# Distance attention: the last of each step's sixteen units gets its weights from VectorE's reciprocal and a square

## The chip, the cores and the metric

The kernel runs on 1 core of a Trainium2 chip. The metric is the device time of one execution in microseconds (us); before the change it is 2928.76 us in the median of 3 runs (2926.71 to 2939.1). Engines are named as in the profile: PE is TensorE, DVE is VectorE, ACT is ScalarE, POOL is GpSimd, SP is SyncE, which here only issues DMAs.

## What is computed

A chain of four blocks over x of 2048 tokens by 128 features: distance attention, a feed-forward with four-bit quantisation, causal attention with rotary embedding, and a small Fourier mixer, each with a layer norm ahead of it and a residual sum. The change lies in the first. Per head (16 heads, 64 features each for Q, K, V and the gate G):

```
d2 = q2[:, None] + k2[None, :] - 2.0 * (Q @ K.T)
D  = sqrt(maximum(d2, 0.0))
W  = power(EPS + D, -2)                      # EPS = 1e-4
W  = W / (EPS + sum(W, axis=-1))
H  = G * (W @ V)                             # then H @ W_out + b_out
```

So every weight is one over the square of EPS plus a distance. The kernel before gets it as exp(-2 ln(D + EPS)).

## The kernel before

All engines run their own queue in order and meet at semaphores. In the function distance_attention the work is cut into 32 steps (8 pairs of heads by 4 blocks of 512 queries). A step has 16 units (c = 0 to 15), one for 128 keys: a tile of 128 keys by 2 x 512 queries, for both heads of the pair, 128x1024 numbers. The weights of units lie in a ring of 24 slots, the scores in two slots of PSUM.

What each engine does for unit c of step s:

- PE (lines 336 to 451): distances(s, c), the four products that give -d2/2 of one unit (L418, L419), as soon as the clip two units before is done; then mix of the unit 19 places back (L434, weights times values, summed in PSUM over the 16 units of a step); then a small product of projections, norms, denominators or outputs at set places (pieces_of). Among these: NQ at c = 9 (needs DVE's square from c = 8), G at c = 11, the output product "O" (L373) at c = 13, which needs the gated rows that DVE writes at c = 12.
- DVE (L578): clip, maximum(-2 x score, 0), from PSUM into the unit's slot of the ring. After the clip of given c it does other work of 512 columns: key rows at c = 0, 1 and 3, denominator at c = 4, a reciprocal of 128x128 (L593) at c = 5, 6, 9 and 11, queries at 7, 8 and 10, the gate (L598, L601) at 12, the output sum at 14, values at 15.
- ACT (lines 453 to 473): per batch of 16 units four square roots over 4 units each (L463), a table load (L464), then by the spans (4, 4, 8) a logarithm (L471) and an exponential (L473) over each span, and a table load back (L459). The square roots wait for clips, the other operations only for ACT itself. The semaphore weighed counts units whose weights are ready.
- POOL (L494, L498): adds up the weights of a step's units into the denominators' sums, one unit at a time, once weighed covers it. Two units make the first addition, so there are fifteen: seven of c = 1 to 7, eight of c = 8 to 15.

A step on ACT is thus a batch that is one step older than the clips that run beside it: while PE and DVE make the scores of step s, ACT turns those of step s - 1 into weights, and PE mixes the units 19 places back. So the mix at c = 3 of a step is the first that needs the first exponential of the batch before; PE's queue stands there until it is done, and with it the scores of c = 4 and all that follow.

The mix and the sums wait for weighed at every fourth unit (PIECE = 4), PE before the mix of units 0, 4, 8 and 12, POOL before the addition that reads them.

Of the kernel before, what the change touches and what calls it, by code (L numbers as in the profile page):

```python
# [12 lines left out]
ALU = mybir.AluOpType  # L13
# [3 lines left out]
P = 128  # L17
# [5 lines left out]
QB = 512  # L23
# [77 lines left out]
def distance_attention(nc, ctx, x, xnT, pairs_in, pairs_out, table_in, k_store, fp4_in, fp4_out):  # L101
# [4 lines left out]
    def sb(name, shape, dt=F32):  # L106
        return ctx.enter_context(nc.sbuf_tensor(f"da_{name}", shape, dt))
# [4 lines left out]
    def sem(name):  # L112
        return ctx.enter_context(nc.semaphore(f"da_{name}"))

    EPS = 1e-4
    STEPS = PAIRS * BLOCKS
    UNITS = TILES
    TOTAL = STEPS * UNITS
    RING = 24
    LAG = 19  # L120
    BATCH = 16
    PIECE = 4
    SPANS = (4, 4, 8)

    head_w = sb("head_w", [P, 2, PW])
    table = sb("table", [P, PAIR_TABLE])
# [5 lines left out]
    weights = sb("weights", [P, RING, 2 * QB])  # L132
# [25 lines left out]
    rooted = sem("rooted")  # L158
    logged = sem("logged")
    weighed = sem("weighed")  # L160
# [13 lines left out]
    q_loaded = [sem("q_loaded0"), sem("q_loaded1")]  # L174
    rden_done = sem("rden_done")
    scaled_done = sem("scaled_done")
    fp4_loaded = sem("fp4_loaded")
    fp4_chain = sem("fp4_chain")
    fp4_stored = sem("fp4_stored")
# [4 lines left out]
    add_q, keep_q = table[:, 2 * P + 2:2 * P + 3], table[:, 2 * P + 3:2 * P + 4]  # L184
    K_STORES, K_LOADS, Q_MOVES, RDEN_PIECES = 8, 4, 8, 4
    INVERT_AT = (5, 6, 9, 11)
    FP4_PARTS = 10
    FP4_SHAPES = ((CHUNK, CHUNKS * E), (CHUNK, CHUNKS * E), (P, INNER))
    FP4_PLACE, FP4_LEVEL = RING - 4, RING - 1
# [27 lines left out]
    def bank_of(piece):  # L217
        return side_at[piece] % 2, side_at[piece] // 2

    @block.sync  # L220
    def _(sp):
# [83 lines left out]
        move_q_aux(0)  # L305
        sp.wait_ge(fp4_chain, FP4_PARTS * len(FP4_SHAPES))
        for n, (parts, width) in enumerate(FP4_SHAPES):
# [29 lines left out]
    def _(pe):  # L337
# [84 lines left out]
        def mix(u):  # L422
            t, c = divmod(u, UNITS)
            p, j = divmod(t, BLOCKS)
            if u % PIECE == 0:
                pe.wait_ge(weighed, u + PIECE)
            if c == 0 and t >= 2:
                pe.wait_ge(scaled_done, t - 1)
            if j == 0 and c % 4 == 0:
                bank, n = bank_of(("V", p, c // 4))  # L430
                pe.wait_ge(side_free[bank], n + 1)
            for half in range(2):
                rows = slice(half * DH, (half + 1) * DH)
                last = pe.matmul(mixed[rows, t % 2, :], values[:, p % 2, c, rows],  # L434
                                 weights[:, u % RING, half * QB:(half + 1) * QB],
                                 start=c == 0, stop=c == UNITS - 1)
            last.then_inc(mixing, 1)
# [16 lines left out]
    def _(act):  # L454
        act.wait_ge(primed, 1)
        spans = 0
        for b in range(TOTAL // BATCH):
# [7 lines left out]
            u = first  # L465
            for span in SPANS:
                w = weights[:, u % RING:u % RING + span, :]
# [7 lines left out]
    @block.gpsimd  # L475
    def _(pool):
        pool.memset(k_both[DH:P, 0, 1, :].bitcast(F32), 0.0)
        pool.memset(q_low[DH:P, :, 0, :].bitcast(F32), 0.0).then_inc(zeroed, 1)
        pool.wait_ge(zeroed, 1)
        pool.memset(k_both[0:DH, 1, 1, :].bitcast(F32), 0.0)  # L480
        pool.memset(q_low[0:DH, :, 1, :].bitcast(F32), 0.0).then_inc(zeroed, 1)
        pool.wait_ge(zeroed, 2)
        pool.memset(ones[:, :], 1.0)
        pool.memset(eps[:, :], EPS).then_inc(primed, 1)
        for u in range(TOTAL):
            t, c = divmod(u, UNITS)
            total = sums[:, t % 2, :]
            if u % PIECE == 0:
                pool.wait_ge(weighed, u + PIECE)
            if c == 1:  # L490
                if t >= 2:
                    bank, n = bank_of(("D", t - 2))
                    pool.wait_ge(side_full[bank], n + 1)
                pool.tensor_tensor(total, weights[:, (u - 1) % RING, :], weights[:, u % RING, :],  # L494
                                   ALU.add).then_inc(summed, 2)
            elif c >= 2:
                pool.wait_ge(summed, u)
                pool.tensor_tensor(total, total, weights[:, u % RING, :], ALU.add).then_inc(summed, 1)  # L498

    @block.vector  # L500
    def _(dve):
# [52 lines left out]
        def rank_four(piece, add, keep):  # L554
            nonlocal rounds
            rounds += 1
            out, free = wait_full(piece)
            dve.tensor_scalar(square[:, :].bitcast(F32R), out, add, None, ALU.add).then_inc(aux_rounded, 1)
            dve.wait_ge(aux_rounded, rounds)
            dve.scalar_tensor_tensor(aux[:, :], square[:, :], keep, out, ALU.mult,  # L560
                                     ALU.add).then_inc(free, 1)
# [9 lines left out]
        def clip(g):  # L571
            dve.wait_ge(scored, g + 1)
            if g == FP4_PLACE:
                dve.wait_ge(fp4_stored, 48)
            if g >= RING:
                dve.wait_ge(mixing, g - RING + 1)
                dve.wait_ge(summed, g - RING + 1)
            dve.tensor_scalar(weights[:, g % RING, :], scores[:, g % 2, :], -2.0, 0.0,  # L578
                              ALU.mult, ALU.max).then_inc(clipped, 1)

        def denominator(t):
            out, free = wait_full(("D", t))
# [27 lines left out]
        def quantise(k):  # L610

            n, part = divmod(k, FP4_PARTS)
            parts, width = FP4_SHAPES[n]
# [40 lines left out]
        for b in range(BLOCKS):  # L654
            keys_high(0, b)
            keys_rest(0, b)
            for _ in range(5):
                if quantised < FP4_PARTS * len(FP4_SHAPES):
                    quantise(quantised)
                    quantised += 1  # L660
            rank_four(("NK", 0, b), add_k, keep_k)
            for _ in range(3):
                if quantised < FP4_PARTS * len(FP4_SHAPES):
                    quantise(quantised)
# [5 lines left out]
        for s in range(STEPS + 2):  # L670
            p, j = divmod(s, BLOCKS)
            more_k, more_q = p + 1 < PAIRS, s + 1 < STEPS
            for c in range(UNITS):
                if s < STEPS:
                    clip(s * UNITS + c)
                if more_k:
                    if c == 0:
                        keys_high(p + 1, j)
                    if c == 1:
                        keys_rest(p + 1, j)  # L680
                    if c == 3:
                        rank_four(("NK", p + 1, j), add_k, keep_k)
                    if c == 15:
                        value(p + 1, j)
                if more_q:
                    if c == 7:
                        queries_high(s + 1)
                    if c == 8:
                        queries_rest(s + 1)
                    if c == 10:  # L690
                        rank_four(("NQ", s + 1), add_q, keep_q)
                if s >= 2:
                    if c == 4:
                        denominator(s - 2)
                    if c in INVERT_AT:
                        invert(s - 2, INVERT_AT.index(c))
                    if c == 12:
                        apply_gate(s - 2)
                    if c == 14:
                        add_out(s - 2)  # L700
# [1200 lines left out]
```

## Time and profile before

The profiled execution took 2925.83 us, its span from the first to the last instruction is 2924.1 us; the median of the three runs is 2928.76.

| | busy us | share of the span | instructions |
|---|---|---|---|
| PE | 2528.5 | 86% | 10104 |
| DVE | 1815.5 | 62% | 2560 |
| ACT | 1896.3 | 65% | 1277 |
| POOL | 1778.8 | 61% | 806 |

The first attention fills 77 to 1,625 us of the span. A share of busy time is a mean over stages: ACT's 65% are close to all of the time in the first attention and about a third in the rest. The mean granted clock of PE is 0.923 of full speed. In the timeline a row gives the start, the time to the end of the last instruction that it merges, the count (x), and in brackets the idle time of the engine before it with what ended it. Busy times of instructions that follow each other overlap a little: a clip of 1.22 us is followed by the next start 1.14 us after its own.

### The profile page before, as it was taken

What the parts mean: (1) busy time and instruction counts of PE and PEld (TensorE: products, weight loads), DVE (VectorE), ACT (ScalarE), POOL (GpSimd) and SP (SyncE); (2) the same over time, 40 slices, a digit from 0 to 9 for tenths busy, and PEclk for the clock granted to TensorE, in tenths of its full rate; (3) what the DMA queues carried; (4) which work ended last, traced back from release to release, by engine and by line L of the source; (5) the groups of instructions that cost most, each with busy time, mean ns of one, the idle gap of its engine ahead of it and who ended that gap; (6) DMA issues with size and microseconds to landing.
All of it is one profiled execution on the core that took longest, in us unless ns stands there. A gap on an engine that the chain in (4) does not pass through costs nothing. (4 is left out here: it accounts for less than half of the span.)

```text
span 2924.1 us, 28967 instructions
## 1 busy us (share of the span) xinstructions
PE 2528.5 (86%) x10104; PEld 1203.2 (41%) x10104; DVE 1815.5 (62%) x2560; ACT 1896.3 (65%) x1277; POOL 1778.8 (61%) x806
## 2 busy tenths in 40 slices
PE   3789999998999998998986547899999998989997
PEld 2434343433434343433332333444444444545443
DVE  6767676767767677766653754656555555546542
ACT  0699999999999999999998221233333333333333
POOL 0277777777777777777777232254546555545654
PEclk7899999999999999999998667899999999999998
DMA  4222121231221212212100012313122212212200
GB/s 137 53 48 67 35 78 36 46 81 35 64 51 39 77 35 49 71 40 67 23 12 1 8 54 55 70 33 72 41 53 50 55 39 55 50 43 46 54 12 19
DMA packets 86369, 143.01 MB, mean 49 GB/s; under 512 B 15170, under 2 KB 20802, under 8 KB 86098
## 3 DMA queue, kind: packets, MB, share of 16 engines
q1 hardware_dynamic: 86226, 141.17, 20.0%
q8 instruction: 81, 1.33, 0.2%
q14 instruction: 62, 0.51, 0.1%
HBM read 37.68 MB, written 27.28 MB: 22 GB/s over the span
## 5 line engine op out<-in xcount | busy, mean ns | idle before, releaser
L498 POOL TENSOR_TENSOR da_sums<-da_sums,da_weights 128x1024 f32<-128x1024 f32 x448 | 1069.3, 2387 | 171.4 <-ACT da_weights L473 134.4
L578 DVE TENSOR_SCALAR da_weights<-da_scores 128x1024 f32<-128x1024 f32 x512 | 624.6, 1220 | 371.9 <-PE da_scores L419 369.2
L1485 ACT ACTIVATE ca_weights<-ca_scores 128x512 f32<-128x512 f32 (+3 forms) x640 | 309.8, 532 | 672.6 <-PE ca_scores L1440 399.5
L1590 POOL TENSOR_TENSOR ca_sums<-ca_sums,ca_weights 128x1024 f32<-128x1024 f32 (+3 forms) x264 | 520.0, 1970 | 331.2 <-ACT ca_weights L1485 326.5
L434 PE MATMUL da_mixed<-da_weights,da_values 128*64 128x512 f32 x2048 | 593.9, 663 | 144.3 <-ACT da_weights L473 144.3
L418 PE MATMUL da_scores<-da_q_high,da_k_both 128*128 128x512 f32 x1024 | 517.7, 506 | 9.3 <-DMA da_q_low<-da_aux 5.7
L463 ACT ACTIVATE da_weights<-da_weights 128x4096 f32<-128x4096 f32 x128 | 456.4, 3614 | 102.2 <-DVE da_weights L578 101.9
L1640 DVE TENSOR_REDUCE ca_maxima<-ca_found 128x1 f32<-128x512 f32 (+3 forms) x640 | 368.3, 606 | 187.8 <-PE ca_found L1369 122.0
L471 ACT ACTIVATE da_weights<-da_weights,da_eps 128x4096 f32<-128x4096 f32 (+1 forms) x96 | 464.8, 4842 | 0.4
L473 ACT ACTIVATE da_weights<-da_weights 128x4096 f32<-128x4096 f32 (+1 forms) x96 | 457.0, 4760 | 9.1 <-ACT da_weights L471 0.4
L419 PE MATMUL da_scores<-da_q_low,da_k_both 128*128 128x512 f32 x1024 | 418.1, 408 | 0.0
L418 PEld LDWEIGHTS da_scores<-da_q_high,da_k_both 128*128 128x128 f32 x1024 | 201.0, 196 | 335.2 <-issue 274.0
L1455 PE MATMUL ca_mixed<-ca_weights,ca_values 128*64 128x512 f32 (+3 forms) x1280 | 307.2, 559 | 0.0
L1369 PE MATMUL ca_found<-ca_k_both,ca_q_high 128*128 128x512 f32 (+3 forms) x640 | 266.9, 473 | 17.3 <-DMA ca_q_high<-ca_top 14.9
L1438 PE MATMUL ca_scores<-ca_q_high,ca_k_both 128*128 128x512 f32 (+3 forms) x640 | 264.9, 414 | 12.3 <-DMA ca_q_low<-ca_aux 12.3
L434 PEld LDWEIGHTS da_mixed<-da_weights,da_values 128*64 128x64 f32 x2048 | 107.8, 142 | 347.7 <-issue 180.5
L494 POOL TENSOR_TENSOR da_sums<-da_weights 128x1024 f32<-128x1024 f32 x32 | 75.5, 2360 | 270.4 <-issue 173.3
L1440 PE MATMUL ca_scores<-ca_q_low,ca_k_both 128*128 128x512 f32 (+3 forms) x640 | 235.4, 368 | 0.0
L419 PEld LDWEIGHTS da_scores<-da_q_low,da_k_both 128*128 128x128 f32 x1024 | 203.2, 198 | 60.0 <-issue 35.4
L1344 PE MATMUL ca_side<-xnT,ca_head_w 128*128 128x512 f32 x256 | 147.2, 660 | 51.5 <-POOL ca_ones L1572 21.7
L1369 PEld LDWEIGHTS ca_found<-ca_k_both,ca_q_high 128*128 128x128 f32 x640 | 119.9, 198 | 167.7 <-DVE ca_maxima L1640 88.3
L1587 POOL TENSOR_TENSOR ca_sums<-ca_weights 128x1024 f32<-128x1024 f32 x24 | 57.1, 2378 | 175.0 <-ACT ca_weights L1485 163.0
(166 smaller groups left out, 2496.9 us busy)
## 6 DMA issues: line engine op xcount, KB each, us to landing
k_store<-da_top SPq DMA_DIRECT2D x128, 128.0 KB
da_k_both<-k_store SPq DMA_DIRECT2D x32, 512.0 KB
da_q_high<-da_top SPq DMA_DIRECT2D x128, 128.0 KB
ca_k_both<-ca_top SPq DMA_DIRECT2D x128, 128.0 KB, 2.3
ca_q_high<-ca_top SPq DMA_DIRECT2D x128, 128.0 KB, 2.3
k_store<-da_rest SPq DMA_DIRECT2D x64, 128.0 KB
da_q_low<-da_rest SPq DMA_DIRECT2D x64, 128.0 KB
ca_k_both<-ca_rest SPq DMA_DIRECT2D x64, 128.0 KB, 2.4
```

Source lines behind the costliest of these rows:

```text
L418: pe.matmul(out, k_both[:, half, 0, keys], q_high[:, s % 2, half, :], start=True, stop=False)
L419: last = pe.matmul(out, k_both[:, half, 1, keys], q_low[:, s % 2, half, :], start=False, stop=True)
L434: last = pe.matmul(mixed[rows, t % 2, :], values[:, p % 2, c, rows], weights[:, u % RING, half * QB:(half + 1) * QB], start=c == 0, stop=c ...
L463: act.activation(w, w, ACT.Sqrt).then_inc(rooted, PIECE)
L471: act.activation(w, w, ACT.Ln, bias=eps[:, 0:1]).then_inc(logged, 1)
L473: act.activation(w, w, ACT.Exp, scale=-2.0).then_inc(weighed, span)
L498: pool.tensor_tensor(total, total, weights[:, u % RING, :], ALU.add).then_inc(summed, 1)
L578: dve.tensor_scalar(weights[:, g % RING, :], scores[:, g % 2, :], -2.0, 0.0, ALU.mult, ALU.max).then_inc(clipped, 1)
L1369: last = pe.matmul(out[:, 0:many * P], q_high[:, t % SLOTS, h, i * P:(i + 1) * P], k_both[:, p % 2, h, 0, at * P:(at + many) * P], start=T ...
L1485: act.activation(weights[:, g % RING, h, c0:QB], scores[:, k % BANKS, c0:QB], ACT.Exp, scale=SCALE).then_inc(weighed, 1)
L1590: pool.tensor_tensor(total, total, new, ALU.add).then_inc(summed, 1)
L1640: dve.tensor_reduce(maxima[:, t % 2, h, i, at // 4:at // 4 + 1], found[:, n % FINDS, 0:many * P], AX.X, ALU.max).then_inc(found_free, 1)
```

## The change

The third span of a batch goes from 8 units to 7, so ACT's logarithm and exponential leave out the last unit of each step (is_divided). Its distances, which ACT has rooted as before, are turned into weights by DVE one step later, in place in the ring: at c = 7 an addition of EPS over the 128x1024 tile and, once that is done (raised), the first of eight reciprocals of 128x128; at c = 8 to 14 one reciprocal each; at c = 15 the product of the tile with itself (squared). In the order of DVE's queue this stands after the clip and the key or query work of the same c and ahead of the inversion, the gate and the output sum of that c. PE and POOL wait for squared before they read that unit; their waits for weighed now count 15 units a step.

```diff
-    SPANS = (4, 4, 8)
+    SPANS = (4, 4, 7)
...
+    DIVIDE_AT = 7
+    PARTS = 2 * QB // P
+    def is_divided(u):
+        return u % UNITS == UNITS - 1
+    def weighed_at(u):
+        return (UNITS - 1) * (u // UNITS) + min(u % UNITS + PIECE, UNITS - 1)
...
             if u % PIECE == 0:
-                pe.wait_ge(weighed, u + PIECE)
+                pe.wait_ge(weighed, weighed_at(u))
+            if is_divided(u):
+                pe.wait_ge(squared, t + 1)
...
             if u % PIECE == 0:
-                pool.wait_ge(weighed, u + PIECE)
+                pool.wait_ge(weighed, weighed_at(u))
+            if is_divided(u):
+                pool.wait_ge(squared, t + 1)
...
+        def divide(t, i):
+            w = weights[:, (t * UNITS + UNITS - 1) % RING, :]
+            if i == 0:
+                dve.wait_ge(rooted, (t + 1) * UNITS)
+                dve.tensor_scalar(w, w, EPS, None, ALU.add).then_inc(raised, 1)
+            if i < PARTS:
+                cols = slice(i * P, (i + 1) * P)
+                dve.wait_ge(raised, t + 1)
+                dve.reciprocal(w[:, cols], w[:, cols]).then_inc(divided, 1)
+            else:
+                dve.wait_ge(divided, PARTS * (t + 1))
+                dve.tensor_tensor(w, w, w, ALU.mult).then_inc(squared, 1)
...
+                if 1 <= s <= STEPS and c >= DIVIDE_AT:
+                    divide(s - 1, c - DIVIDE_AT)
                 if s >= 2:
                     if c == 4:
                         denominator(s - 2)
```

## Rows read from the trace of the kernel before

**Rows 1.** Busy time by stretch: us, then busy (count) per engine, PEclk, DMA share, GB/s
```profile
core 0: us, PE busy (x) PEld busy (x) DVE busy (x) ACT busy (x) POOL busy (x), PEclk, DMA share, GB/s
200.00:800.00 600.00, 552.68 (x2006) 236.68 (x2004) 432.16 (x474) 580.38 (x154) 454.25 (x191) 0.94 0.23 56
```

**Rows 2.** Waits of ACT, 200 to 1,480 us: total, times, longest
```profile
ACT da_weights L463 <- DVE da_weights L578: 34.0, 27, 1.9
```

**Rows 3.** Timeline of ACT, one step: start, us, instruction, count, idle before
```profile
820.70 3.62 ACT L473 ACTIVATE da_weights<-da_weights 128x4096 f32<-128x4096 f32 x1
...
859.46 3.62 ACT L463 ACTIVATE da_weights<-da_weights 128x4096 f32<-128x4096 f32 x1 [1.73 <-DVE da_weights L578]
...
868.20 3.62 ACT L473 ACTIVATE da_weights<-da_weights 128x4096 f32<-128x4096 f32 x1
...
879.03 7.12 ACT L471 ACTIVATE da_weights<-da_weights,da_eps 128x8192 f32<-128x8192 f32 x1
886.25 7.04 ACT L473 ACTIVATE da_weights<-da_weights 128x8192 f32<-128x8192 f32 x1
```

**Rows 4.** Timeline of PE, the same step
```profile
824.37 1.98 PE L434 MATMUL da_mixed<-da_weights,da_values 128*64 128x512 f32 x4 [3.51 <-ACT da_weights L473]
...
832.35 1.08 PE L434 MATMUL da_mixed<-da_weights,da_values 128*64 128x512 f32 x4
...
850.86 0.50 PE L418 MATMUL da_scores<-da_q_high,da_k_both 128*128 128x512 f32 x1
...
852.99 1.16 PE L373 MATMUL da_side<-da_head_o,da_scaled 128*128 128x128 f32 x8
```

**Rows 5.** Timeline of DVE, the same step, clips 7 to 15
```profile
837.57 1.23 DVE L578 TENSOR_SCALAR da_weights<-da_scores 128x1024 f32<-128x1024 f32 x1 [0.89 <-PE da_scores L419]
...
840.02 1.22 DVE L578 TENSOR_SCALAR da_weights<-da_scores 128x1024 f32<-128x1024 f32 x1
...
844.83 1.22 DVE L578 TENSOR_SCALAR da_weights<-da_scores 128x1024 f32<-128x1024 f32 x1 [0.29 <-PE da_scores L419]
...
849.96 1.22 DVE L578 TENSOR_SCALAR da_weights<-da_scores 128x1024 f32<-128x1024 f32 x1 [0.47 <-PE da_scores L419]
851.10 0.68 DVE L598 TENSOR_TENSOR da_scaled<-da_mixed,da_scaled 128x512 f32<-128x512 f32 x1
851.88 0.75 DVE L601 SCALAR_TENSOR_TENSOR da_scaled<-da_side,da_head_o,da_scaled 128x512 f32<-128x512 f32 x1
...
855.12 1.23 DVE L578 TENSOR_SCALAR da_weights<-da_scores 128x1024 f32<-128x1024 f32 x1 [1.35 <-PE da_scores L419]
...
858.14 1.23 DVE L578 TENSOR_SCALAR da_weights<-da_scores 128x1024 f32<-128x1024 f32 x1 [1.21 <-PE da_scores L419]
```

**Rows 6.** The reciprocal's line: duration in ns, shortest/median/longest
```profile
L593 DVE RECIPROCAL da_scaled<-da_scaled x128: 894/942/953, 174.8 to 1619.4; 128x128 f32<-128x128 f32 x128
```

**Rows 7.** Timeline of DVE at the stage's end, four reciprocals in a row
```profile
1579.12 3.39 DVE L593 RECIPROCAL da_scaled<-da_scaled 128x128 f32<-128x128 f32 x4
```

**Rows 8.** Groups of DVE by line and shape: count, busy us, mean ns, idle before
```profile
L1813 DVE TENSOR_TENSOR x<-x,bias_rows 128x2048 f32<-128x2048 f32 x2 | 4.6, 2293 | 2.8 <-PEq L63 2.8
...
L850 DVE TENSOR_SCALAR ff_offset<-ff_offset 128x704 bf16<-128x704 bf16 x8 | 2.7, 335 | 0.9 <-ACT ff_offset L921 0.9
```

**Rows 9.** Timeline of POOL, the same step
```profile
826.88 14.78 POOL L498 TENSOR_TENSOR da_sums<-da_sums,da_weights 128x1024 f32<-128x1024 f32 x6
845.86 19.72 POOL L498 TENSOR_TENSOR da_sums<-da_sums,da_weights 128x1024 f32<-128x1024 f32 x8 [4.20 <-ACT da_weights L473]
```

**Rows 10.** Timeline of DVE and POOL in the feed-forward
```profile
1661.66 0.88 DVE L844 TENSOR_TENSOR ff_level<-ff_hidden,ff_inverse 128x704 f32<-128x704 f32 x1
...
1677.73 1.38 POOL L908 TENSOR_TENSOR ff_hidden_q<-ff_level,ff_scale 128x704 f32<-128x704 f32 x1 [4.86 <-DVE ff_level L860]
1677.89 1.97 DVE L844 TENSOR_TENSOR ff_level<-ff_hidden,ff_inverse 128x704 f32<-128x704 f32 x1
```

**Rows 11.** Timeline of PE in the second attention
```profile
2169.59 1.12 PE L1344 MATMUL ca_side<-xnT,ca_head_w 128*128 128x512 f32 x2 [2.62 <-DVE ca_outputs L1652]
...
2572.07 2.07 PE L1344 MATMUL ca_side<-xnT,ca_head_w 128*128 128x512 f32 x2 [2.62 <-DVE ca_outputs L1652]
```

More of the change, by code:

```diff
@@ L176, in distance_attention @@
     scaled_done = sem("scaled_done")
+    raised = sem("raised")
+    divided = sem("divided")
+    squared = sem("squared")
     fp4_loaded = sem("fp4_loaded")
```

## Prediction

> **What bounds the kernel now.** The change lies in the first attention, which fills 77 to 1,625 us of the span, so everything is read there; the other stages run the same instructions as before.
>
> First view, busy time by stretch: between 200 and 800 us ACT is busy 580.4 of 600 us, PE 552.7, POOL 454.3 and DVE 432.2 [rows 1]. ACT looks like the bound, with DVE having 28% to spare, and the change moves work from the one to the other. But a share of busy time doesn't say which wait ends last, and ACT isn't quite full.
>
> Second view, the waits: from 200 to 1,480 us ACT waited 34.0 us, 27 times, each time at a square root for DVE's clip [rows 2]. That is once in all but one of the steps there. So ACT isn't the last to arrive: it is ready for the fourth square root of a step before DVE has clipped that step's last unit.
>
> Third view, the timeline of one step, engine by engine. I count from E, the end of the first exponential of a batch. E is 820.70 + 3.62 = 824.32 in this step and 868.20 + 3.62 = 871.82 in the next [rows 3]. At E, PE, which had waited 3.51 us, goes on with the mix of c = 3 [rows 4]. From there PE and DVE work through clips 4 to 15 with no further help from ACT: clip 7 starts at 837.57 (E + 13.25), clip 12 at 849.96 (E + 25.64), clip 15 at 858.14 (E + 33.82) [rows 5]. The fourth square root follows at 859.46, 1.73 us after ACT was free. Then come the table load, the first logarithm and the first exponential, and E again: 871.82 - 858.14 = 13.68 us [rows 3, 5]. So the loop is 33.82 us of PE and DVE, then 13.68 us of ACT, 47.5 together. The rest of ACT's step, the second and third spans among it, lies beside this loop and has 1.73 us to spare. What happens to DVE between clip 7 and clip 15 is on the loop; what happens after clip 15, up to the wait of PE, has 3.5 us of cover.
>
> **ACT's part.** One span of 8 units becomes 7. The 8-unit logarithm takes 7.12 us and the exponential 7.04 [rows 3]; an eighth of each is 0.89 + 0.88 = 1.77 us a step, as an estimate. In 32 steps that is 57 us of ACT's work. By the loop above it buys nothing in a step where ACT already waits; it lengthens that wait from 1.73 to 3.5 us. It is paid once, at the end of the stage, where nothing but the last span holds POOL's last sums: -1.8 us.
>
> **DVE's part.** In each step, after clips 7 to 14, DVE now does one reciprocal of 128x128, and after clip 7 also an addition over 128x1024 with a wait for its own result. After clip 15 comes a square of 128x1024. The existing reciprocal of the same shape takes 942 ns in the median, and four in a row take 3.39 us, so one occupies between 0.83 and 0.94 us; I take 0.88 [rows 6, 7]. That DVE's other idle time can't take this work is seen from the gaps: between clip 7 and clip 15 DVE was idle for 0.29, 0.47, 1.35 and 1.21 us, 3.32 in all of 20.57 us [rows 5], and the window is to take in eight reciprocals, 7.0 us, and the addition. The 28% lie elsewhere, before clip 7 above all, where DVE waits for PE.
>
> The addition has no row of its own. Low end: the bf16 scaling in the feed-forward, SBUF to SBUF, does 704 elements in 335 ns, so 1024 at its rate are 0.49 us; high end: the clip, f32 of the same width, out of PSUM, 1.22 us [rows 5, 8]. I take the middle, 0.86, and 0.04 us until its own result is seen. It also meets POOL. POOL's six additions of this batch run from 826.88 to 841.66 with one after the other [rows 9], and DVE's addition would start at 840.02 (where clip 8 started [rows 5]), inside the last of them. In the feed-forward a DVE operation that reads only SBUF, issued 0.16 us after a POOL operation, took 1.97 us in place of 0.88 and ended 0.75 us after POOL did [rows 10]: it stood still until about 0.13 us before POOL's end. The same here is 841.66 - 0.13 - 840.02 = 1.5 us. The reciprocals read SBUF too and show no such wait: their longest is 953 ns [rows 6]. I hold the addition to be nearer to the feed-forward's case, a plain pass at 1.25 ns an element (0.88 us for 704), than to a reciprocal at 7.4 (942 ns for 128). So its price is A = 1.5 + 0.86 + 0.04 = 2.4 us; the bounds are 0.53 (no wait, the fast rate) and 2.8 (wait, the slow rate).
>
> The Trainium skill (SBUF — State Buffer, "Who interferes with whom") has a rule that speaks against this change: a DVE operation in a two-port mode, and one with two SBUF inputs, excludes POOL and is excluded by it for a whole instruction, and a scaling or addition with a constant from SBUF to SBUF can run in such a mode. The 1.97 us above agree for two inputs; no row here shows it for one. By that rule A is 2.4, without it 0.9. Its page VectorE: DVE Perf Modes ("The perf-mode tier table") puts f32 additions of a constant at two elements a cycle, 1,227 ns for 2,048; about 0.69 us for 1,024 would be the estimate, and the sum 5 us lower.
>
> **The walk.** Clip 7 stays at E + 13.25. From clip 7 to clip 12 DVE needed 12.39 us with 0.76 of idle time, 11.63; five reciprocals add 4.4 and the addition A: clip 12 starts at E + 29.3 + A. Behind it come now clip (1.14 to the next start), the sixth reciprocal 0.88, and the two gate operations, which end 0.78 + 0.75 later, at E + 32.8 + A [rows 5]. PE's output product of c = 13 waits for them and starts about 0.15 us later, at E + 33.0 + A; before, it started at 852.99, E + 28.67 [rows 4]. From there to clip 15 it is PE that sets the pace, 858.14 - 852.99 = 5.15 us, and the two last reciprocals fit into DVE's gaps of 1.35 and 1.21. Clip 15 starts at E + 38.1 + A in place of 33.82: 4.3 + A = 6.7 us more a step. The 13.68 us from clip 15 to E are a chain of ACT and don't move.
>
> What follows clip 15 is covered. The square, 1.2 us by half of the 128x2048 addition's 2,293 ns [rows 8], moves clip 0 by less than 1 us, and PE's 3.5 us of waiting at c = 3 hide it; without that cover it would cost its 1.2. POOL and PE now wait for unit 15 by a semaphore of its own. POOL is through its seven other additions long before (eight took 19.72 us after the third span [rows 9]) and sits idle; PE comes to that unit at c = 2, three clips after the square in DVE's order, so neither waits on the loop. Of DVE's own new waits, the one for rooted distances at c = 7 is met 8.7 us before E (the fourth square root ends at 863.08 [rows 3]); the others are for its own results, and what stands behind them in its queue is priced with them.
>
> How many steps: the divisions run from the second step on. 29 steps (t = 2 to 30) have the whole sequence: 29 x 6.7 = 194. The first has no inversion and no gate, the last no queries, so that DVE has some 4 us fewer in the window and most of it is absorbed: 2 us each, an estimate. Sum: 194 + 4 - 1.8 = 196 us. The profiled execution has a span of 2924.10 and a time of 2925.83; the median shown is 2928.76, 2.9 more. So 2925.8 + 196 + 2.9 = 3125.
>
> **Rivals.** *The addition doesn't wait for POOL.* A lies between 0.53 and 1.26, a step grows by 4.8 to 5.6, and the time is 2928.8 + 29 x 4.8 + 2 = 3070 to 3093. For it: the reciprocals run beside POOL undisturbed. Against: the feed-forward's rows.
>
> *PE's clock falls a second time.* After its wait of 3.51 us PE runs at the lower of its levels, 1.2 GHz: a mix of four products takes 1.98 us in place of 1.08 [rows 4]. In the new order PE is done with the scores and mix of c = 13 about 0.4 us after clip 12 starts (clip 11 ends 1.7 us before that, and a unit's scores and mix take the 2.13 us from 850.86 to 852.99 [rows 4]), and the output product must wait until 3.7 us after it: 3.3 us of idle time. Waits of 2.62 us in the second attention were followed once by full clock (1.12 us for two products) and once by half (2.07) [rows 11]. If it falls, the 5.15 us to clip 15 grow by the ratio of 1.98 to 1.08 to 9.4: 4.3 more a step, 29 x 11.0 + 2 = 321, 3250. Against it: PE then reaches c = 3 later, waits there for less, and may keep its clock after E. My sum takes it at nothing and the range takes it in.
>
> *ACT is the bound after all* (the other side). If the window held 9 us of idle DVE time in place of 3.3, nothing would be added, and if the clips came early enough, ACT's 1.77 us would come back each step: 2928.8 - 57 = 2872. It decides at 3.3 us of added work before clip 15; the eight reciprocals alone are 6.6 even at 0.83. For it speaks only ACT's busy share. *Hidden without a gain*: the work fits, but clips 4 to 15 keep PE's pace; then only the tail's 1.8 us are won, 2927.
>
> **How the numbers follow.** Forecast, with the spread of the reciprocal's price: 0.52. No wait for POOL: 0.17. A second fall of the clock, in some or in all steps: 0.22. Hidden: 0.05. ACT bound: 0.04. The range goes from just under the first rival's low end, 3065 (reciprocals at 0.83 take off some us more), to most of the second rival's, 3240 (a fall in nearly every step); that leaves out the last two cases and the edges of the others. By over 0.5% (14.6 us, about what a measurement of this kernel can tell from no change) it is faster with 0.04, the same with 0.05, slower with 0.91.
>
> **What would show it.** In the changed kernel's timeline a step should take about 54 us in place of 47.5; ACT's wait before the fourth square root should be near 10 us and stand in every step; DVE should have no idle time between clip 7 and clip 13; the addition after clip 7 should last about 2.4 us (0.5 to 1.2 if POOL doesn't hold it); PE should wait about 3.3 us for the gate before the output product, and the products after it tell by their length whether the clock fell; the wait of PE at c = 3 should still be 3.5 us. I am wrong if ACT still runs without gaps, or if clip 15 keeps its place after E.

## The result, and the profile after

The changed kernel takes 3094.35 us in the median of 4 runs (3084.4 to 3105.84), the kernel before, run beside it, 2928.65. The ratio is 1.0563, with a 95% interval of 1.0528 to 1.0597: slower by 165.7 us, where 196 were forecast. The profiled execution took 3084.4 us with a span of 3082.6; 158.5 of the difference are between the two spans, the rest is the place of the two profiled runs among the others.

Busy time by stretch, in the changed kernel:

```profile
core 0: us, PE busy (x) PEld busy (x) DVE busy (x) ACT busy (x) POOL busy (x), PEclk, DMA share, GB/s
200.00:800.00 600.00, 509.28 (x1811) 222.19 (x1811) 479.84 (x536) 499.38 (x138) 408.29 (x171) 0.93 0.20 49
```

Against [rows 1], ACT is down from 580 to 499 us, PE from 553 to 509, DVE up from 432 to 480. No engine looks full any more. In the page's costliest groups, the two of DVE and the one of ACT that matter:

```profile
L595 DVE TENSOR_SCALAR da_weights<-da_scores 128x1024 f32<-128x1024 f32 x512 | 615.2, 1202 | 301.7 <-PE da_scores L432 300.0
...
L478 ACT ACTIVATE da_weights<-da_weights 128x4096 f32<-128x4096 f32 x128 | 456.5, 3613 | 313.4 <-DVE da_weights L595 313.1
...
L607 DVE RECIPROCAL da_weights<-da_weights 128x128 f32<-128x128 f32 x256 | 240.5, 941 | 1.1
```

ACT now idles for 313 us ahead of its square roots (L478), all of it for DVE's clip. The waits of 200 to 1,560 us, in total, times and longest, say how often:

```profile
ACT da_weights L478 <- DVE da_weights L595: 218.9, 26, 9.6
...
POOL da_sums L515 <- DVE da_weights L610: 126.1, 26, 6.0
...
PE da_mixed L449 <- ACT da_weights L488: 93.1, 26, 5.2
...
PE da_side L386 <- DVE da_scaled L632: 72.1, 25, 2.9
```

ACT's wait for the clip, 1.9 us at most before [rows 2], is up to 9.6 and stands in every step. The wait of PE for the gate (L386 is the output product) is new: 25 times, 2.9 us each.

One step of the changed kernel, ACT first. E, the end of a batch's first exponential, is 843.89 + 3.62 = 847.51, and the next 896.25 + 3.62 = 899.87:

```profile
843.89 3.62 ACT L488 ACTIVATE da_weights<-da_weights 128x4096 f32<-128x4096 f32 x1
...
854.73 6.27 ACT L486 ACTIVATE da_weights<-da_weights,da_eps 128x7168 f32<-128x7168 f32 x1
861.08 6.18 ACT L488 ACTIVATE da_weights<-da_weights 128x7168 f32<-128x7168 f32 x1
...
887.51 3.62 ACT L478 ACTIVATE da_weights<-da_weights 128x4096 f32<-128x4096 f32 x1 [8.30 <-DVE da_weights L595]
...
896.25 3.62 ACT L488 ACTIVATE da_weights<-da_weights 128x4096 f32<-128x4096 f32 x1
```

The third span takes 6.27 + 6.18 where it took 7.12 + 7.04 [rows 3]: 1.71 us off, against 1.77 estimated. All of it, and more, goes into the wait of 8.30. Now DVE, from clip 7 to the square:

```profile
859.52 1.23 DVE L595 TENSOR_SCALAR da_weights<-da_scores 128x1024 f32<-128x1024 f32 x1 [0.91 <-PE da_scores L432]
...
861.98 0.97 DVE L603 TENSOR_SCALAR da_weights<-da_weights 128x1024 f32<-128x1024 f32 x1
862.99 0.95 DVE L607 RECIPROCAL da_weights<-da_weights 128x128 f32<-128x128 f32 x1
863.86 1.16 DVE L595 TENSOR_SCALAR da_weights<-da_scores 128x1024 f32<-128x1024 f32 x1
...
875.97 1.16 DVE L595 TENSOR_SCALAR da_weights<-da_scores 128x1024 f32<-128x1024 f32 x1
877.05 0.93 DVE L607 RECIPROCAL da_weights<-da_weights 128x128 f32<-128x128 f32 x1
877.90 0.62 DVE L629 TENSOR_TENSOR da_scaled<-da_mixed,da_scaled 128x512 f32<-128x512 f32 x1
878.63 0.75 DVE L632 SCALAR_TENSOR_TENSOR da_scaled<-da_side,da_head_o,da_scaled 128x512 f32<-128x512 f32 x1
...
886.20 1.22 DVE L595 TENSOR_SCALAR da_weights<-da_scores 128x1024 f32<-128x1024 f32 x1 [0.45 <-PE da_scores L432]
```

Between clip 7 and the gate no row has a bracket: DVE doesn't idle. The addition (L603) holds the queue for 1.01 us and the sixth reciprocal stands ahead of the gate. PE shows what that does; the first two rows are from this step, the rest are the output products of three steps:

```profile
847.56 1.08 PE L449 MATMUL da_mixed<-da_weights,da_values 128*64 128x512 f32 x4 [3.51 <-ACT da_weights L488]
...
850.20 1.98 PE L449 MATMUL da_mixed<-da_weights,da_values 128*64 128x512 f32 x4
...
512.25 1.13 PE L386 MATMUL da_side<-da_head_o,da_scaled 128*128 128x128 f32 x8 [2.89 <-DVE da_scaled L632]
...
879.53 1.85 PE L386 MATMUL da_side<-da_head_o,da_scaled 128*128 128x128 f32 x8 [2.89 <-DVE da_scaled L632]
...
931.91 2.05 PE L386 MATMUL da_side<-da_head_o,da_scaled 128*128 128x128 f32 x8 [2.89 <-DVE da_scaled L632]
```

The wait is 2.87 to 2.89 us in all 26 steps counted below. Behind it the eight products take 1.13 us in some steps, much as before the change (1.16 [rows 4]), and 1.82 to 2.05 in the others: PE's clock has fallen to its lower level of 1.2 GHz.

The table load that opens each batch of logarithms gives the length of the steps. In the 26 steps from 157.85 to 1,522.80 us it is 52.50 us in the mean; before, from 156.84 to 1,380.55, 47.07. That is 5.43 more a step and 141 us in all; the next three steps give 14.5, the first and the last 2.5. The lengths fall into three kinds, 50.84 (6 of the 26), 52.4 and 53.5 to 53.7, and the short kind is always the one whose output product takes 1.13.

### The profile page after: what moved, and what is told of

Its sections match the earlier page's. It is cut to its first block and busy times, and to the rows that moved or that the text cites. A ratio compares the mean times of both kernels' runs of the same rounds, so it can differ in the third digit from the quotient of the medians.

```text
span 3082.6 us, 29319 instructions
## 1 busy us (share of the span) xinstructions
PE 2558.7 (83%) x10104; PEld 1224.4 (40%) x10104; DVE 2086.4 (68%) x2880; ACT 1841.9 (60%) x1277; POOL 1788.7 (58%) x806
## 5 line engine op out<-in xcount | busy, mean ns | idle before, releaser
L595 DVE TENSOR_SCALAR da_weights<-da_scores 128x1024 f32<-128x1024 f32 x512 | 615.2, 1202 | 301.7 <-PE da_scores L432 300.0
L478 ACT ACTIVATE da_weights<-da_weights 128x4096 f32<-128x4096 f32 x128 | 456.5, 3613 | 313.4 <-DVE da_weights L595 313.1
L431 PE MATMUL da_scores<-da_q_high,da_k_both 128*128 128x512 f32 x1024 | 525.6, 513 | 27.2 <-DVE da_weights L595 20.8
L486 ACT ACTIVATE da_weights<-da_weights,da_eps 128x4096 f32<-128x4096 f32 (+1 forms) x96 | 437.4, 4557 | 0.4
L488 ACT ACTIVATE da_weights<-da_weights 128x4096 f32<-128x4096 f32 (+1 forms) x96 | 429.6, 4475 | 9.1 <-ACT da_weights L486 0.4
L432 PE MATMUL da_scores<-da_q_low,da_k_both 128*128 128x512 f32 x1024 | 426.3, 416 | 0.0
L607 DVE RECIPROCAL da_weights<-da_weights 128x128 f32<-128x128 f32 x256 | 240.5, 941 | 1.1
L1377 PE MATMUL ca_side<-xnT,ca_head_w 128*128 128x512 f32 x256 | 147.2, 660 | 51.6 <-POOL ca_ones L1605 21.7
```

Of the source, the lines that this page charges most:

```text
L431: pe.matmul(out, k_both[:, half, 0, keys], q_high[:, s % 2, half, :], start=True, stop=False)
L432: last = pe.matmul(out, k_both[:, half, 1, keys], q_low[:, s % 2, half, :], start=False, stop=True)
L478: act.activation(w, w, ACT.Sqrt).then_inc(rooted, PIECE)
L486: act.activation(w, w, ACT.Ln, bias=eps[:, 0:1]).then_inc(logged, 1)
L488: act.activation(w, w, ACT.Exp, scale=-2.0).then_inc(weighed, span)
```

## The experiments

Each ratio is against runs of the kernel before that were made beside the experiment.

**ACT's half of the change alone.** The 16th unit of each step is left as bare distances, which are mixed and summed as weights; spans (4, 4, 7), no DVE work.

```diff
             if is_divided(u):
-                pe.wait_ge(squared, t + 1)
+                pe.wait_ge(rooted, u + 1)
...
-                if 1 <= s <= STEPS and c >= DIVIDE_AT:
-                    divide(s - 1, c - DIVIDE_AT)
```

(POOL's wait is edited in the same way.)

> ACT's part alone: spans (4, 4, 7), no division; the sixteenth unit of each step keeps its bare distances as weights (PE and POOL wait for its square root instead). Theory (the loop is PE and DVE from the first exponential to clip 15, then ACT to the next first exponential): only the few steps in which ACT did not wait for clip 15 and the stage's end get shorter, 2918 to 2929 us. Rival (ACT's 65% are the bound): 32 x 1.77 us less, 2872.

Measured: 2915.82 (2910.53 to 2918.99) against 2931.82, ratio 0.9943 (0.9925 to 0.9961). Taking 55 us of work off ACT (32 times 1.71) gives 16, 2 us more than the expected range and far from what a bound on ACT would give. ACT isn't the bound, as the prediction read it; the slack in ACT's wait is where the rest went (its 28 waits for the clip from 200 to 1,480 us total 70.7 us in this kernel, against 34.0 in 27 [rows 2]).

**The change, with ACT's time given back.** Two copies of 128x1024 on ACT before the third exponential.

```diff
+                if span == 7:
+                    for _ in range(2):
+                        copies += 1
+                        act.activation(w[:, 6, :], w[:, 6, :], ACT.Copy).then_inc(refilled, 1)
+                        act.wait_ge(refilled, copies)
```

> The changed kernel, with about 2 us of work given back to ACT in each step (two copies of one unit onto itself between the logarithm and the exponential of the third span). Theory: ACT has 8 to 10 us of waiting at the fourth square root, so nothing changes: 3094 within 10. Rival (ACT's gain was real and DVE's loss was larger still): 32 x 2 us more, 3155 or over.

Measured: 3096.76, ratio 1.0559 (1.0533 to 1.0586), the changed kernel's 1.0563 again. In the changed kernel ACT's shorter span buys nothing; the waits for the clip take up the copies (longest 7.4 us in place of 9.6).

**The same DVE work in DVE's own gaps.** The addition and four reciprocals go behind the clip of c = 3, where DVE waits for the scores that PE makes after E, the rest behind c = 13, 14 and 15; none stands between clip 4 and the gate.

```diff
-    DIVIDE_AT = 7
+    DIVIDE_AT = {3: (0, 1, 2, 3), 13: (4,), 14: (5,), 15: (6, 7, 8)}
...
-                if 1 <= s <= STEPS and c >= DIVIDE_AT:
-                    divide(s - 1, c - DIVIDE_AT)
                 if s >= 2:
...
+                if 1 <= s <= STEPS:
+                    for i in DIVIDE_AT.get(c, ()):
+                        divide(s - 1, i)
```

> The same DVE instructions at other places: addition and four reciprocals at c = 3 (behind the key work, where DVE waited 4.8 us for PE before), one reciprocal each behind c = 13 and 14 (gaps of 1.35 and 1.21 us), two and the square at c = 15, where PE's wait of 3.5 us covers them. Theory (the place in the loop decides, not the amount): 2920 to 2945. Rival (DVE's added 10 us a step are what costs): 3080 to 3100.

Measured: 2906.96 (2896.2 to 2911.43), ratio 0.991 (0.9884 to 0.9935). The same instructions on the same engine make the kernel faster instead of 5.6% slower, so it is their place that costs, not their amount. It is 13 us better than the expected range, too. Its stretch from 200 to 1,480 us, two of its waits there, and the addition's line (shortest, median and longest in ns):

```profile
200.00:1480.00 1280.00, 1150.18 (x4366) 495.83 (x4366) 1205.05 (x1289) 1213.73 (x333) 1000.48 (x416) 0.99 0.22 53
```

```profile
PE da_scores L431 <- DVE da_weights L595: 55.1, 47, 2.6
PE da_mixed L449 <- ACT da_weights L488: 52.3, 28, 3.7
```

```profile
L603 DVE TENSOR_SCALAR da_weights<-da_weights x32: 683/2029/2680, 119.2 to 1540.4; 128x1024 f32<-128x1024 f32 x32
```

DVE is busy in 1,205 of 1,280 us, and yet the kernel is faster. PE's wait at c = 3 has split in two, one of about 1.6 us for E and one of 1.4 for a clip held up by the addition and the reciprocals, and the granted clock is 0.99, against 0.93 in the changed kernel and 0.94 in the kernel before. The clock is the likely source of the unexpected gain; no run takes it apart from the rest here.

**The output product one place later.** O moves to c = 14, the values to c = 13 and DVE's output sum to c = 15, so that PE has a unit's products to do while DVE comes to the gate.

```diff
-            found[4], found[11], found[13] = ("D", s - 2), ("G", s - 2), ("O", s - 2)
+            found[4], found[11], found[14] = ("D", s - 2), ("G", s - 2), ("O", s - 2)
...
-            found[0], found[2], found[14] = ("K", p + 1, j), ("NK", p + 1, j), ("V", p + 1, j)
+            found[0], found[2], found[13] = ("K", p + 1, j), ("NK", p + 1, j), ("V", p + 1, j)
...
-                    if c == 14:
+                    if c == 15:
                         add_out(s - 2)
```

> The changed kernel with two of PE's side products exchanged: the output product goes from c = 13 to 14, the values from 14 to 13, and DVE's output sum from c = 14 to 15. Theory (PE's wait of 2.9 us for the gate, and the lower clock after it, are a term of their own on top of DVE's work): clip 15 is then set by DVE, 2.7 to 3.7 us earlier a step, 2990 to 3020. Rival (DVE's queue alone sets clip 15, PE's wait is only its shadow): 3080 to 3100.

Measured: 3036.37, ratio 1.0352 (1.0333 to 1.0371). 58 us come back and PE's wait for the gate is gone, as the theory has it, but the time lies 16 us above the range it gave. A step is 49.3 or 51.8 us. Two steps that follow each other, the long kind first: DVE's addition, then PE's first two mixes behind E and its product for the norm:

```profile
835.93 2.62 DVE L603 TENSOR_SCALAR da_weights<-da_weights 128x1024 f32<-128x1024 f32 x1
...
886.90 0.97 DVE L603 TENSOR_SCALAR da_weights<-da_weights 128x1024 f32<-128x1024 f32 x1
```

```profile
820.69 1.97 PE L449 MATMUL da_mixed<-da_weights,da_values 128*64 128x512 f32 x4 [3.83 <-ACT da_weights L488]
...
824.60 1.74 PE L449 MATMUL da_mixed<-da_weights,da_values 128*64 128x512 f32 x4
...
841.32 1.13 PE L371 MATMUL da_side<-da_square,da_table 128*128 128x512 f32 x2 [2.60 <-DVE da_square L563]
...
872.48 1.08 PE L449 MATMUL da_mixed<-da_weights,da_values 128*64 128x512 f32 x4 [3.83 <-ACT da_weights L488]
...
875.28 1.98 PE L449 MATMUL da_mixed<-da_weights,da_values 128*64 128x512 f32 x4
...
890.65 1.12 PE L371 MATMUL da_side<-da_square,da_table 128*128 128x512 f32 x2 [0.97 <-DVE da_square L563]
```

Where PE's clock is low through both mixes behind E (1.97 and 1.74), the addition starts 15.24 us after the first and takes 2.62; where it is low in only one of them (1.08 and 1.98), it starts 14.42 us after the first and takes 0.97. Those 0.8 us put it into the next of POOL's sums, and PE's norm waits for it. This is the hold that the prediction priced.

**Fillers for the clock.** Useless products of 128x512 on PE go into the score slot that the next distances overwrite: three ahead of the mix of c = 3 in the kernel before, or two ahead of the output product in the changed kernel. They are there to fill the wait and have no other use.

```diff
+        def fill(s, c, n):
+            g = s * UNITS + c
+            pe.wait_ge(clipped, g)
+            for _ in range(n):
+                pe.matmul(scores[:, (g + 1) % 2, 0:QB], sel_k, xnT[:, 0:QB], start=True, stop=True)
...
+                if c == 3 and 1 <= s < STEPS:
+                    fill(s, c, 3)
```

> The kernel before, with three products of 128x512 without use put on PE ahead of the mix of c = 3, into the score slot that the next unit overwrites: they fill some 3 of the 3.5 us that PE waits for the first exponential. Theory (that wait makes PE's clock fall to 1.2 GHz, and the slow stretch after it is what makes a step 47.1 us in place of ACT's 45.7): 26 x 1.4 = 36 us less, about 2893. Rival (the clock is not what sets a step): 2929 or somewhat over.

> The changed kernel, with two such products ahead of the output product of c = 13, filling some 2.2 of the 2.9 us that PE waits for the gate. Theory (the clock falls there in most steps, and a step takes 52.4 to 53.6 us in place of the 50.8 of the steps without): all steps near 50.8, 26 x 1.7 = 43 us less, about 3050. Rival (DVE's queue sets clip 15 whatever PE's clock): 3094.

Changed kernel, filled (`c == 13 and 2 <= s < STEPS`, two products): 3053.91, ratio 1.0449 (1.0426 to 1.0471), 40 us back. The eight products take 1.13 us in all 26 steps. 22 of the steps are now 50.8 us, the four others 53.3; in these four the addition takes 2.4 to 2.6 us, held by POOL, as the prediction had it for every step. The mean is 51.2. Of the changed kernel's 5.43 us a step the second fall of the clock is thus 1.3 by this run with its four long steps, and 1.7 by the distance of its mean step from its shortest kind.

Kernel before, filled: 2928.95 against 2925.41, ratio 1.0012 (0.9993 to 1.0031). The expectation of a gain missed. The clock is up, at 0.99 from 200 to 1,480 us, but 19 of the 26 steps take 46.5 us (one of them 46.8) and seven 48.1, and in each of them PE has a second wait for ACT, of 1.7 to 2.0 us:

```profile
823.65 1.08 PE L434 MATMUL da_mixed<-da_weights,da_values 128*64 128x512 f32 x4 [0.94 <-ACT da_weights L481]
...
845.12 1.08 PE L434 MATMUL da_mixed<-da_weights,da_values 128*64 128x512 f32 x4 [1.72 <-ACT da_weights L481]
```

The second row is the mix of c = 11, which needs the third exponential. So a second loop lies close under the first: the third exponential ends 21.46 us after E, PE and DVE need some 11.3 from there to clip 15, and ACT's chain 13.7: 46.5 a step. A faster PE can't go under it. The prediction had this span down as lying beside the loop, with time to spare. In the kernel before the second loop already sets 11 of the 26 steps, those of 46.5 to 46.8 us: of PE's 38 waits for an exponential from 200 to 1,480 us 27 stand at c = 3, and these 11, of 0.2 to 0.5 us, at c = 11.

```profile
PE da_mixed L434 <- ACT da_weights L473: 101.7, 38, 5.2
```

What the filler gains in the other 15, some 15 us, it mostly loses again in the seven steps of 48.1, some 11 us: there PE's clock falls behind the longer wait at c = 11. The product for the gate behind that wait, in one of the seven and in one of the 19:

```profile
374.74 1.97 PE L346 MATMUL da_side<-xnT,da_head_o 128*128 128x512 f32 x2
```

```profile
328.26 1.12 PE L346 MATMUL da_side<-xnT,da_head_o 128*128 128x512 f32 x2
```

**ACT's half alone, filled in the same way,** tests that second loop: the shorter span ends it 1.7 us sooner, so the filler should now pay.

> ACT's part alone (third span of 7, no division, the sixteenth unit keeps bare distances) and PE's wait at c = 3 filled by three products without use. New theory after the filled kernel before stayed at 2929: there are two loops, one from the first exponential over c = 3 (47.5 us, slowed by PE's clock) and one from the third exponential over c = 11 (46.5 us, where PE then waited 1.7 us); easing either alone gains little. Together: a step near 44.8 to 45.5, 2865 to 2890. Rival (no second loop; filling PE's wait is useless): as ACT's part alone, 2916.

Measured: 2868.41 (2861.02 to 2870.67) against 2933.56, ratio 0.9781 (0.9756 to 0.9806); the granted clock in the stretch is 1.00. The steps are 44.77 us, 46.5 less 1.7. The second loop is real, and it is there that ACT's part of the change is worth something.

**The change without its addition.** EPS is left out of the 16th unit's distances, and with it the addition and its wait.

```diff
-                dve.tensor_scalar(w, w, EPS, None, ALU.add).then_inc(raised, 1)
...
-                dve.wait_ge(raised, t + 1)
```

> The changed kernel without the addition of EPS on DVE (the sixteenth unit's weights are the inverse squares of the bare distances). Theory: the addition's own 1.0 us comes off each of 29 steps, 3065. Rival (the addition costs the 2.4 us of the prediction, the wait for POOL being hidden in its neighbours): 3025.

Measured: 3054.64 (3048.61 to 3055.99), ratio 1.0438 (1.042 to 1.0455). The steps are 51.2 to 51.6 us, in the mean 1.3 less than with it. From clip 7 to clip 12 they take 15.43 us in place of 16.42 to 16.60, so the addition costs 1.0 to 1.2 us a step, not 2.4; this is nearer to the theory's figure than to the rival's. The output product still stands behind a wait of 2.88 us, and the clock falls in every step: clip 15 comes 6.6 to 6.7 us after that product's start, against 5.1 in the short kind above.

**One more place between scores and mix, in the kernel before.** E is then needed at c = 4.

```diff
-    LAG = 19
+    LAG = 20
```

> The kernel before with the mixes one unit later (20 places behind the scores in place of 19), so that PE waits for the first exponential at c = 4 and has one unit less to do from there to clip 15. Theory (this loop sets the step): ACT's 45.7 us become the step, 2890 to 2900. Rival (ACT is the bound anyway, or the same wait comes back elsewhere): 2925 to 2932.

Measured: 2891.96, ratio 0.9886 (0.9867 to 0.9904). A step is 45.67 us and ACT runs without a gap (the four square roots are one row):

```profile
827.54 14.15 ACT L463 ACTIVATE da_weights<-da_weights 128x4096 f32<-128x4096 f32 x4
```

So 45.67 us is what ACT alone needs. Only now is it the bound, and only now should its 1.7 us a step count in full; the last run below tests it.

**Both together, twice.** First LAG = 20 with the divisions at 4, 13, 14 and 15 (`DIVIDE_AT = {4: (0, 1, 2, 3), 13: (4,), 14: (5,), 15: (6, 7, 8)}`, the rest as in the gaps above).

> Division in DVE's gaps (addition and four reciprocals at c = 4, one each at 13 and 14, two and the square at 15) and the mixes one unit later (20 places). Theory: with PE's loop shorter by a unit, ACT is the bound, and only now its 1.77 us a step come back: 44.0 to 45 us a step, 2840 to 2870. Rival (DVE, now busy over 90% of the step, takes over): 2890 to 2907.

Measured: 2923.53 against 2933.56, ratio 0.9971 (0.9958 to 0.9984): both theories missed. DVE, POOL and PE in one step, and the addition's line:

```profile
822.99 2.89 DVE L603 TENSOR_SCALAR da_weights<-da_weights 128x1024 f32<-128x1024 f32 x1
825.91 3.39 DVE L607 RECIPROCAL da_weights<-da_weights 128x128 f32<-128x128 f32 x4
```

```profile
822.93 15.07 POOL L515 TENSOR_TENSOR da_sums<-da_sums,da_weights 128x1024 f32<-128x1024 f32 x6
```

```profile
830.43 0.50 PE L431 MATMUL da_scores<-da_q_high,da_k_both 128*128 128x512 f32 x1 [2.78 <-DVE da_weights L595]
```

```profile
L603 DVE TENSOR_SCALAR da_weights<-da_weights x32: 683/2886/2904, 118.5 to 1570.5; 128x1024 f32<-128x1024 f32 x32
```

At c = 4 the addition is issued 0.06 us after POOL's first of six sums and stands still until that is over: 2.89 us, in at least half of the steps. The clip that PE needs comes behind it, and PE waits 2.78 us.

So the addition goes to c = 2, ahead of E, when POOL has nothing to sum, and the square behind clip 0 of the step after:

```diff
-    DIVIDE_AT = 7
+    EARLY = {0: (9,), 2: (0,)}
+    LATE = {3: (1, 2, 3), 4: (4,), 13: (5,), 14: (6,), 15: (7, 8)}
```

(part 0 is the addition, 1 to 8 the reciprocals, 9 the square, the one of two steps ago). With LAG = 19 and with LAG = 20:

> Division in DVE's gaps, spread further: the addition at c = 2 and the square at c = 0 of the next step, both while POOL waits for weights (in the first version at these places they took 2.0 and 2.2 us in place of 0.7 and 1.2, held by POOL's additions); reciprocals three at c = 3, one at 4, 13 and 14, two at 15. Theory: some 1 us less before clip 4 and clip 0, 2885 to 2907. Rival (these waits lie beside the loop): 2907.

> The spread division with the mixes 20 places behind. Theory: ACT's bound of 44.0 us a step, 2835 to 2865, at or below the other version with 20 places. Rival (DVE bound): as the version with 19 places.

Measured, with LAG = 19: 2881.65 (2875.87 to 2886.24), ratio 0.9824 (0.9796 to 0.9851), some 3 us better than expected, although the square at its new place is still held by POOL (2.56 us in the median); and with LAG = 20: 2838.73 (2835.25 to 2842.23), ratio 0.9684 (0.966 to 0.9708). The second is 95 us faster than the kernel before and the fastest of all. Its stretch from 200 to 1,480 us, its four square roots and its addition:

```profile
200.00:1480.00 1280.00, 1194.39 (x4530) 515.19 (x4528) 1208.90 (x1333) 1269.01 (x350) 1068.20 (x437) 0.99 0.22 53
```

```profile
801.00 14.15 ACT L479 ACTIVATE da_weights<-da_weights 128x4096 f32<-128x4096 f32 x4
```

```profile
L603 DVE TENSOR_SCALAR da_weights<-da_weights x32: 674/677/957, 114.5 to 1476.2; 128x1024 f32<-128x1024 f32 x32
```

ACT is busy for 1,269 of 1,280 us, and a step is 43.97 us: the 45.67 of ACT alone, less the 1.70 of the shorter span. Here the change gives what ACT's busy share seemed to promise.

## Why the prediction was right, and where not

Direction and mechanism hold: ACT wasn't the bound, the divisions lie on the loop between clip 7 and clip 15, and PE waits for the gate. The predicted step is 54.2 us, the measured ones beside are 52.36 and 53.54 (from E at 847.51 to 899.87 and on to 953.41). By pieces:

| us | forecast | measured |
|---|---|---|
| E to clip 7 | 13.25 | 12.01, 11.95 |
| clip 7 to clip 12 | 11.63 + 4.4 + 2.4 = 18.4 | 16.45, 16.53 |
| clip 12 to the output product | 3.7 | 3.56, 3.56 |
| output product to clip 15 | 5.15 | 6.67, 7.83 |
| clip 15 to E | 13.68 | 13.67, 13.67 |

Over the 26 steps the pieces are 11.98, 16.49, 3.56, 6.78 and 13.68 us in the mean; in the kernel before they are 12.67, 12.54, 3.03, 5.15 and 13.68.

- *The addition at 2.4 us* was the term furthest off: it took 1.01 us from its start to the next instruction's. The hold by POOL is real (2.89 us in the run with LAG = 20, up to 2,808 ns in the changed kernel's tail), but the place was computed from a clip 7 that came 1.24 us too late. At 861.98 POOL was in the last part of the fifth of its six sums of 2.5 us, not in the sixth, so that little was left to wait for.

```profile
850.10 15.10 POOL L515 TENSOR_TENSOR da_sums<-da_sums,da_weights 128x1024 f32<-128x1024 f32 x6
```

```profile
L603 DVE TENSOR_SCALAR da_weights<-da_weights x32: 716/1008/2808, 134.6 to 1739.3; 128x1024 f32<-128x1024 f32 x32
```

 Without a hold it takes 0.68 us (the last run), under the middle value of 0.86 that I took. The Trainium skill's estimate of about 0.69 (VectorE: DVE Perf Modes, "The perf-mode tier table") agrees with the 677 ns. The Trainium skill's rule that such an operation, in a two-port mode, excludes POOL and is excluded by it (SBUF — State Buffer, "Who interferes with whom") agrees with the 2,886 ns beside POOL; the prediction had no row for it with one input, and here it held.
- *"Clip 7 stays at E + 13.25"* failed. It was read from a step in which PE's clock is low through both mixes behind E, 1.98 us at 824.37 [rows 4] and again at the next:

```profile
828.28 1.98 PE L434 MATMUL da_mixed<-da_weights,da_values 128*64 128x512 f32 x4
```

 In the changed kernel it is never low through both: in the step shown they take 1.08 and 1.98 us, in the 26 steps at most 3.06 together, and clip 7 comes 11.89 to 12.03 us after E. In the two steps of the table this is worth 1.24 and 1.30 us. The forecast took one step's clock for every step's; in the kernel before, too, clip 7 comes at E + 11.8 to 12.0 in 11 of the 26 steps.
- *The second fall of the clock, "taken at nothing"*, was wrong: 20 of the 26 steps have it, and filling the wait gives 40 us back. At 1.5 to 2.8 us in these steps it is smaller than the 4.3 of the rival: in the step shown PE is back at full clock with the next mix (1.13 us at 883.01), ahead of clip 15, where the rival had it low up to there. The predicted 3.3 us of PE's wait measured 2.89.
- *The reciprocals at 0.88, ahead of the gate* were right to the size of 0.02: 0.86 from start to start, 941 ns in the mean, never held. The clips in between start 1.07 us ahead of the next instruction, 0.07 less than before, a third of a us over five.
- *The tail's 1.8 us* came back only in part. POOL's last eight sums start 28.5 us after the last table load in place of 30.2, 1.7 sooner, but they take 0.9 longer:

```profile
1594.63 19.38 POOL L498 TENSOR_TENSOR da_sums<-da_sums,da_weights 128x1024 f32<-128x1024 f32 x8 [4.34 <-ACT da_weights L473]
```

```profile
1751.52 20.24 POOL L515 TENSOR_TENSOR da_sums<-da_sums,da_weights 128x1024 f32<-128x1024 f32 x8 [2.29 <-ACT da_weights L488]
```

 The square (2.42 us at 1,759.83) meets them, and the sum issued beside it takes 3.14 us in place of 2.34. So 0.8 us are left at the stage's end. In the whole time they don't show: the last table load is 158.6 us later than before and the span 158.5 longer, the stages behind, which the change leaves alone, having taken 0.7 us more.
- *The square, the c = 3 wait and ACT's wait* did as told: PE waits 3.51 us at c = 3, the square of 1.22 us moves nothing, and ACT's wait stands in every step, 6.6 to 9.6 us where "near 10" was told.
- *Of the rivals*, ACT as the bound is out (ACT's half alone gives 16 us), and hidden work is out. The addition without a wait is nearly what happened, and the time lies 1 us above the 3,093 of that rival; but the fall of the clock happened also. The first took about 1.4 us a step off the sum and the second put about 1.7 on. What else came off is the earlier clip 7.

The errors are of both signs: per step 1.24 and 1.98 too long ahead of clip 12, 0.1 behind it, and 1.5 to 2.7 too short at the end. That the sum came out within 31 us is in part luck.

What the prediction didn't see at all is the second loop, through the third exponential to c = 11. Clips 4 to 15 "with no further help from ACT" was wrong in 11 of the 26 steps of the kernel before. It doesn't bind the changed kernel, where clip 15 comes 18.94 us after the third exponential in the step shown and the loop needs 11.3; but it decides what a filler or a shorter span of ACT is worth.

Open: what decides in which steps PE's clock falls behind the same 2.88 us. No run here tells it. That the three kinds of steps mix differently from run to run would explain the wide spread of the changed kernel's runs; this is argued, not shown.

## What to carry to other kernels

Ask of work that is moved to a less busy engine where it stands between that engine's two ends of the loop, not how much idle time the engine has in all: the same 9 us of DVE work a step come out 5.6% slower behind clips 7 to 15, and 0.9 to 1.8% faster than before where DVE waited anyway. And relieving an engine that waits pays only once the loop it waits on is shortened; find each loop through it, the second as well, before you count its saved time. When a step of a chain is priced by what runs beside it on another engine, shift the other engine's timeline too, since a microsecond of error in the place turned a hold of 1.5 us into one of 0.3.

## What the runs showed of the hardware

- A DVE addition of a constant, f32, 128x1024 from SBUF to SBUF, takes 0.68 us with POOL idle, half of what a clip of the same size out of PSUM takes (1.2 us). Beside POOL's sums it stands still until the running one is over: 2.0 us in the median in one run and 2.9 in another. The profile books all that as DVE's busy time: the rows of 2.62 and 2.89 us above have no idle time in front, and only the spread of the durations on a line shows it. The square, with both inputs in SBUF, does the same (1.2 us without, 2.2 to 2.6 in the median when it meets POOL). POOL is held as well: the sum issued beside the square in the changed kernel's tail took 3.14 us in place of 2.34. The reciprocal never was: 894 to 955 ns over 256 in the changed kernel.
- The same wait of PE, 2.88 us, is followed by full clock in some steps and by the lower level in others (1.13 against 1.82 to 2.05 for eight products), and in the kernel before with its filler a wait of 1.7 us is followed by the lower level in seven steps of 26 (1.97 against 1.12 for two). In the run where PE's long wait became two of 1.6 and 1.4 us, the granted clock of the stretch was 0.99, against 0.93 and 0.94 in the changed kernel and the kernel before.
